# Softmax sums from ScalarE's summing exponential, last norms of three groups on ScalarE, and new order lists, in an eight-graph GNN stack

**Profile.** The page is one execution under the profiler, slowest core; times in us unless marked ns, Lnnn a source line. Parts: engine busy times, 40 slices in busy tenths (PEclk is TensorE's granted clock), DMA queues, the critical chain, the costliest instruction groups (busy, mean ns, idle before and its releaser), DMA issues.

```text
span 102.7 us, 1904 instructions; the slowest of 8 cores (100.3 to 102.7 us)
## 1 busy us (share of the span) xinstructions
PE 91.5 (89%) x586; PEld 83.1 (81%) x586; DVE 76.3 (74%) x274; ACT 56.0 (55%) x142; POOL 56.0 (55%) x104
## 2 busy tenths in 40 slices
PE   5999999999999999999999999997599999999000
PEld 4789899889899999999978689885489899998000
DVE  1444899642796968894588978999949799999950
ACT  5004254645928647564399899976742933434200
POOL 2000004489499999999986344049984530422550
PEclk9999998889999999999999999999999999999975
DMA  2999987810000000000000000000000000021152
GB/s 78 88 74 314 390 245 229 280 55 0 0 0 0 0 6 3 0 0 3 0 6 0 0 0 0 3 0 0 0 0 6 0 0 0 0 102 49 60 148 56
DMA packets 5017, 5.64 MB, mean 55 GB/s; under 512 B 1168, under 2 KB 3728, under 8 KB 5008
## 3 DMA queue, kind: packets, MB, share of 16 engines
q1 hardware_dynamic: 5008, 5.52, 20.2%
HBM read 4.47 MB, written 1.05 MB: 54 GB/s over the span
## 4 chain that ended last, share of the span: by engine, by line
PE 77%; DVE 13%; issue 2%; POOL 2%; POOLq 1%; ACT 1%; DVEq 0%
PE ps L352 16%; PE ps L346 14%; PE ps L476 8%; PE ps L357 7%; PE ps L473 4%; PE ps L428 4%; PE ps L504 4%; PE ps L498 3%; DVE bn L725 3%; PE ps L538 3%; PE ps L553 3%; DVE VY L841 3%; DVE X L744 3%; PE ps L531 3%; PE ps L405 2%
## 5 line engine op out<-in xcount | busy, mean ns | idle before, releaser
L1076 POOL TENSOR_TENSOR vare<-mv,eps 128x2 f32<-128x2 f32 x15 | 3.4, 224 | 19.2 <-DVE mv L729 19.2
L987 ACT ACTIVATE X<-VY,nmr,rstd 128x256 f32<-128x256 f32 x15 | 9.0, 600 | 6.9 <-POOL nmr L1083 6.9
L725 DVE BATCH_NORM_STATS2 bn<-VY 128x6 f32<-128x256 f32 x32 | 12.0, 413 | 0.0
L1080 POOL TENSOR_TENSOR rstd<-vare,neg_half 128x2 f32<-128x2 f32 x15 | 10.7, 710 | 0.0
L922 ACT ACTIVATE r<-ps,b_sb 128x256 f32<-128x256 f32 x16 | 6.6, 472 | 7.1 <-PE ps L346 4.0
L346 PE MATMUL ps<-wuv_hi,FT_hi 128*128 128x256 f32 x32 | 9.6, 299 | 0.0
L744 DVE TENSOR_SCALAR X<-VY,mv,rstd 128x256 f32<-128x256 f32 x17 | 8.7, 514 | 0.8 <-POOL rstd L1072 0.4
L1032 POOL TENSOR_TENSOR HTB<-HT,Binv 128x256 f32<-128x256 f32 x2 | 1.2, 613 | 14.8 <-DVE Binv L659 14.8
L357 PE MATMUL ps<-ones 128*128 128x256 f32 x22 | 7.9, 523 | 1.2 <-DVE ones L590 1.2
L346 PE MATMUL ps<-wuv_hi,FT_lo 128*128 128x256 f32 x32 | 9.0, 281 | 0.0
L346 PE MATMUL ps<-wuv_lo,FT_hi 128*128 128x256 f32 x32 | 9.0, 281 | 0.0
(11 more groups left out here) (144 smaller groups left out, 291.5 us busy)
## 6 DMA issues: line engine op xcount, KB each, us to landing
raw_w<-in_w_t SPq DMA_DIRECT2D x2, 512.0 KB, 8.4
out_x<-X SPq DMA_DIRECT2D x3, 256.0 KB, 2.5
adj_run<-in_adj_t SPq DMA_DIRECT2D x2, 256.0 KB, 5.6
X<-in_x SPq DMA_DIRECT2D x2, 256.0 KB, 7.6
X<-in_x SPq DMA_DIRECT2D x1, 512.0 KB, 8.0
raw_qk_t<-in_wqk_t SPq DMA_DIRECT2D x1, 512.0 KB, 10.0
raw_gat_t<-in_gat_w_t SPq DMA_DIRECT2D x1, 256.0 KB, 10.5
raw_gat<-in_gat_w SPq DMA_DIRECT2D x1, 256.0 KB, 10.2
```

The costliest lines, as they stand in the source:

```text
L725: T.bn_stats(bn6[:, layer, g, q, :], V[:, g, q, :]).then_inc(s_bn[layer], 1)
L987: A(X[:, g, q, :], V[:, g, q, :], ACT.Identity, scale=rstd[:, layer, g, q:q + 1], bias=nmr[:, layer, g, q:q + 1]).then_inc(s_xna[layer], 1)
L1080: P.tensor_tensor(rstd[:, layer, g, :], vare[:, layer, g, :], neg_half[:, 0:G], ALU.pow).then_inc(s_rstd[layer], 1)
```

**Starting point.**

| | before |
|---|---|
| median of 3 runs | 104.36 us (104.3 to 106.0) |
| the profiled execution's own time | 105.06 us |
| its span on the slowest core | 102.7 us |
| spans of the 8 cores | 100.3 to 102.7 us |
| PE / PEld busy | 91.5 (89%) / 83.1 us |
| DVE busy | 76.3 us (74%) |
| ACT / POOL busy | 56.0 / 56.0 us |

**Computes.**

```python
def layernorm(x, eps=1e-5): ...              # over the last axis

# 0: hypergraph convolution, twice, with relu and layer norm between
Dn = 1 / einsum('nce,ne->nc', H, adj[:, 0, :]);  Be = 1 / H.sum(axis=1)
conv = lambda x, W, b: Dn * (H @ (Be * (H.T @ (x @ W.T)))) + b
h = layer_norm(relu(conv(x, W1, b1)), gamma, beta)          # 512 features
x = layernorm(x + (conv(h, W2, b2) + x))
# 1: graph attention, softmax over axis 1 of the masked scores
e = leaky_relu(Wh1 + Wh2.T, 0.2);  att = softmax(where(adj > 0.5, e, -9e15), axis=1)
x = layernorm(x + elu(att @ (x @ W)))
# 2: GCN
x = layernorm(x + tanh(norm(adj) @ (x @ W) + b))
# 3: one softmax over the 128 nodes of each graph
qk = x @ Wqk;  q, k = split(qk);  v = x @ Wv
w = (1 / 16) * mask * einsum('bid,bid->bi', q, adj @ (k * mask))     # 128 numbers per graph
x = layernorm(x + softmax(w, axis=1)[:, :, None] * v)
```

**Patch.**

`p_sum` is gone. `e_col` first runs the exponential over each graph's row in PSUM (128 x 128, the argument already spread by `wrows`) with a running sum into `esum`, and then the exponential of the column as before; `p_of` takes the reciprocal of `esum`. `norm3` of groups 0, 1 and 2 has both graphs on ScalarE. The order lists of all four engines are new: TensorE has 10 `warm` steps for 11, `S_product:0` comes after 5 of them for 7, and one `warm` comes after `hb:1`; on VectorE `mask_of`, `g_parts`, `W2_center`, `px_low`, `degrees`, `smask_cols` and some norms stand elsewhere.

```diff
--- before.py
+++ after.py
@@ -5,38 +5,38 @@
 CORES = 8
 GROUP = 2
 PE_ORDER = """
-    warm:0 warm:1 warm:2 warm:3 warm:4 warm:5 warm:6 S_product:0 warm:7 warm:8 S_product:1 D_rows:0 px:0 warm:9
-    warm:10 D_rows:1 ha:0 px:1 hb:0 g_sum ha:1 ya:0 S_product:2 yb:0 b_sum hb:1 D_rows:2 S_product:3 ss:0 px:2
-    D_rows:3 qk_product ha:2 hb:2 px:3 wa_product py:0 ya:1 yb:1 ss:1 ha:3 hb:3 py:1 x1T:0 ya:2 yb:2 ss:2 wh:0 ya:3
-    py:2 x1T:1 yb:3 ss:3 wh1_rows:0 wh:1 x1T:2 py:3 wh1_rows:1 hp:0 wh:2 x1T:3 wh1_rows:2 hp:1 wh:3 nx:0 wh1_rows:3
-    hp:2 agg:0 nx:1 hp:3 agg:1 nx:2 agg:2 nx:3 z:0 x3T:0 agg:3 u:0 x3T:1 z:1 x3T:2 z:2 wrows:0 u:1 u:2 p_sum:0
-    wrows:1 v:0 p_sum:1 x3T:3 wrows:2 z:3 v:1 u:3 p_sum:2 v:2 wrows:3 v:3 p_sum:3
+    warm:0 warm:1 warm:2 warm:3 warm:4 S_product:0 warm:5 S_product:1 px:0 D_rows:0 warm:6 D_rows:1 warm:7 warm:8
+    ha:0 px:1 hb:0 ha:1 hb:1 g_sum warm:9 S_product:2 ya:0 yb:0 b_sum D_rows:2 ss:0 S_product:3 px:2 qk_product
+    D_rows:3 ha:2 hb:2 wa_product py:0 px:3 ya:1 yb:1 ss:1 x1T:0 ha:3 hb:3 py:1 ya:2 yb:2 ss:2 wh:0 ya:3 py:2
+    wh1_rows:0 x1T:1 yb:3 ss:3 wh:1 x1T:2 wh1_rows:1 py:3 hp:0 wh:2 x1T:3 wh1_rows:2 hp:1 wh:3 nx:0 wh1_rows:3 hp:2
+    agg:0 nx:1 hp:3 agg:1 nx:2 agg:2 nx:3 z:0 x3T:0 agg:3 u:0 x3T:1 z:1 x3T:2 wrows:0 z:2 u:1 u:2 wrows:1 v:0 x3T:3
+    z:3 wrows:2 v:1 u:3 v:2 wrows:3 v:3
 """
 DVE_ORDER = """
-    const HT_of:0 weights_of:0 B_inv:0 HTB_dve:0 HT_of:1 B_inv:1 HTB_dve:1 D_inv:0 D_inv:1 px_scaled PT_of:1 W1_low
-    g_parts px_low:1 HT_of:2 weights_of:1 B_inv:2 W2_center b_parts b2_halved D_inv:2 HT_of:3 B_inv:3 PT_of:2
-    D_inv:3 PT_of:3 h_var:0 px_low:2 PT_first r_high_a:1 y_of:0 r_low_a:1 r_high_b:1 degrees v0:0 mask_of:0
-    r_high_b:2 px_low:3 wa_cols h_var:1 r_high_a:2 norm0:0 r_low_a:2 y_of:1 v0:1 r_high_b:3 r_high_a:3 mask_of:1
-    r_low_a:3 h_var:2 norm0:1 y_of:2 v0:2 h_var:3 e_mask:0 norm0:2 y_of:3 e_rec:0 v0:3 smask_cols e_mask:1 v1_pos:0
-    norm0:3 e_rec:1 v1:0 e_mask:2 norm1:0 v1_pos:1 e_rec:2 v1:1 e_mask:3 v1_pos:2 norm1:1 e_rec:3 v1:2 agg_b:0
+    const HT_of:0 weights_of:0 B_inv:0 HTB_dve:0 HT_of:1 B_inv:1 HTB_dve:1 D_inv:0 D_inv:1 px_scaled PT_of:1
+    mask_of:0 W1_low px_low:1 g_parts HT_of:2 weights_of:1 B_inv:2 HT_of:3 B_inv:3 W2_center b_parts b2_halved
+    D_inv:2 r_high_b:1 PT_of:2 D_inv:3 h_var:0 px_low:2 PT_of:3 PT_first r_high_a:1 y_of:0 r_low_a:1 v0:0 px_low:3
+    norm0:0 degrees r_high_b:2 r_high_a:2 wa_cols h_var:1 y_of:1 r_low_a:2 r_high_b:3 v0:1 r_high_a:3 h_var:2
+    r_low_a:3 mask_of:1 norm0:1 y_of:2 v0:2 e_mask:0 norm0:2 h_var:3 y_of:3 e_rec:0 v0:3 e_mask:1 v1_pos:0 norm0:3
+    e_rec:1 v1:0 e_mask:2 norm1:0 v1_pos:1 e_rec:2 v1:1 e_mask:3 smask_cols v1_pos:2 norm1:1 e_rec:3 v1:2 agg_b:0
     v1_pos:3 norm1:2 v1:3 agg_b:1 v2_stat:0 norm1:3 agg_b:2 norm2:0 v2_stat:1 x3_low:0 v2_stat:2 norm2:1 agg_b:3
-    norm2:2 uz:0 x3_low:1 x3_low:2 v2_stat:3 w_max:0 uz:1 norm2:3 p_of:0 w_max:1 uz:2 v3:0 w_max:2 x3_low:3 p_of:1
-    norm3:0 v3:1 uz:3 p_of:2 norm3:1 w_max:3 v3:2 p_of:3 v3:3 norm3:2 norm3:3
+    norm2:2 uz:0 x3_low:1 w_max:0 x3_low:2 v2_stat:3 uz:1 norm2:3 p_of:0 uz:2 w_max:1 v3:0 x3_low:3 p_of:1 w_max:2
+    v3:1 uz:3 p_of:2 w_max:3 v3:2 p_of:3 v3:3 norm3:3
 """
 ACT_ORDER = """
-    table S_of:0 S_of:1 D_row_copy W1_high r_a:0 px_high:1 r_b:0 r_a:1 r_sq:0 S_of:2 W2_high beta_row adjTm_of:0
-    S_of:3 adjTm_of:1 h_mean2:0 r_b:1 px_high:2 r_sq:1 uv_raw r_b:2 r_a:2 px_high:3 r_sq:2 ATd_of:0 h_mean2:1
-    UV_high r_a:3 ATd_of:1 norm0:0 x1_copy:0 r_b:3 h_mean2:2 adjTm_of:2 adjTm_of:3 r_sq:3 norm0:1 x1_copy:1
-    wh_cols:0 h_mean2:3 score_of:0 norm0:2 e_exp:0 wh_cols:1 ATd_of:2 wh_scaled:0 x1_copy:2 score_of:1 h_exp:0
-    e_exp:1 norm0:3 wh_cols:2 wh_scaled:1 x1_copy:3 score_of:2 h_exp:1 e_exp:2 norm1:0 wh_cols:3 wh_scaled:2
-    nx_copy:0 score_of:3 h_exp:2 e_exp:3 norm1:1 wh_scaled:3 nx_copy:1 h_exp:3 norm1:2 tanh:0 nx_copy:2 tanh:1
-    ATd_of:3 norm1:3 norm2:0 tanh:2 nx_copy:3 x3_high:0 z_of:0 norm2:1 tanh:3 norm2:2 x3_high:1 z_of:1 x3_high:2
-    z_of:2 e_col:0 e_col:1 norm2:3 x3_high:3 z_of:3 norm3:0 e_col:2 norm3:1 e_col:3 norm3:2
+    table S_of:0 S_of:1 D_row_copy W1_high px_high:1 r_b:0 r_a:0 r_sq:0 S_of:2 r_b:1 W2_high r_a:1 beta_row S_of:3
+    h_mean2:0 px_high:2 r_sq:1 r_a:2 uv_raw r_b:2 px_high:3 r_sq:2 norm0:0 adjTm_of:0 adjTm_of:1 h_mean2:1 r_a:3
+    r_b:3 x1_copy:0 UV_high h_mean2:2 r_sq:3 ATd_of:0 norm0:1 wh_cols:0 ATd_of:1 x1_copy:1 score_of:0 adjTm_of:2
+    h_mean2:3 norm0:2 e_exp:0 wh_cols:1 ATd_of:2 wh_scaled:0 x1_copy:2 score_of:1 h_exp:0 e_exp:1 norm0:3 wh_cols:2
+    wh_scaled:1 x1_copy:3 score_of:2 h_exp:1 e_exp:2 norm1:0 wh_cols:3 wh_scaled:2 nx_copy:0 score_of:3 h_exp:2
+    e_exp:3 norm1:1 wh_scaled:3 nx_copy:1 h_exp:3 norm1:2 tanh:0 adjTm_of:3 nx_copy:2 ATd_of:3 tanh:1 norm1:3
+    norm2:0 tanh:2 nx_copy:3 x3_high:0 z_of:0 norm2:1 tanh:3 norm2:2 x3_high:1 z_of:1 x3_high:2 z_of:2 e_col:0
+    norm2:3 e_col:1 x3_high:3 z_of:3 e_col:2 norm3:0 e_col:3 norm3:1 norm3:2
 """
 POOL_ORDER = """
-    identity HTB_of:2 AT_of:0 sq_sum:0 HTB_of:3 W2_low xb_of:0 h_rstd:0 xb_of:1 sq_sum:1 r_low_b:1 deg_rsqrt
-    scale0:0 r_low_b:2 h_rstd:1 xb_of:2 sq_sum:2 AT_of:1 scale0:1 r_low_b:3 h_rstd:2 xb_of:3 sq_sum:3 scale0:2
-    h_rstd:3 UV_low scale0:3 scale1:0 scale1:1 scale1:2 v2:0 scale1:3 scale2:0 v2:1 v2:2 scale2:1 scale2:2 v2:3
+    identity HTB_of:2 sq_sum:0 HTB_of:3 xb_of:0 r_low_b:1 xb_of:1 W2_low h_rstd:0 sq_sum:1 xb_of:2 scale0:0
+    r_low_b:2 h_rstd:1 AT_of:0 deg_rsqrt sq_sum:2 xb_of:3 scale0:1 h_rstd:2 r_low_b:3 sq_sum:3 scale0:2 h_rstd:3
+    AT_of:1 UV_low scale0:3 scale1:0 scale1:1 scale1:2 v2:0 scale1:3 scale2:0 v2:1 v2:2 scale2:1 scale2:2 v2:3
     scale2:3 scale3:0 scale3:1 scale3:2 scale3:3
 """
 
@@ -75,7 +75,7 @@
 
     PLAIN = (0,)
 
-    ON_DVE = (((0,),) * 4,) * 3 + (((0,),) * 3 + ((0, 1),),)
+    ON_DVE = (((0,),) * 4,) * 3 + (((), (), (), (0, 1)),)
 
     HTB_ON_DVE = (0, 1)
 
@@ -272,7 +272,7 @@
 
         s_zps, s_z, s_u, s_v, s_wcol, s_wrow, s_wmax = (sem("s_zps"), sem("s_z"), sem("s_u"), sem("s_v"),
                                                         sem("s_wcol"), sem("s_wrow"), sem("s_wmax"))
-        s_ecol, s_psum, s_prec, s_pcol, s_v3 = sem("s_ecol"), sem("s_psum"), sem("s_prec"), sem("s_pcol"), sem("s_v3")
+        s_ecol, s_erow, s_prec, s_pcol, s_v3 = sem("s_ecol"), sem("s_erow"), sem("s_prec"), sem("s_pcol"), sem("s_v3")
 
         block = ctx.enter_context(nc.Block())
 
@@ -575,12 +575,8 @@
                     nc.tensor.transpose(w_rows_of(g)[:, q, :], wcol[:, g, q:q + 1].to_broadcast([N, N]), ident[:]
                                         ).then_inc(s_wrow, 1)
 
-            def p_sum(g):
-                pe.wait_ge(s_ecol, done(g, G))
-                mm(ps[:, 2 * g + 1, N:N + G], ones[:, 0:N], ecol[:, g, :], start=True, stop=True).then_inc(s_psum, 1)
-
             run((warm, g_sum, b_sum, wa_product, qk_product, S_product, D_rows, px, ha, hb, ya, yb, ss, py, x1T, wh,
-                 wh1_rows, hp, nx, agg, x3T, z, u, v, wrows, p_sum), PE_ORDER)
+                 wh1_rows, hp, nx, agg, x3T, z, u, v, wrows), PE_ORDER)
 
         @block.vector
         def _(dve):
@@ -829,9 +825,10 @@
                 T.reduce_max(nwmax[:, g, :], w_rows_of(g), AX.X, negate=True).then_inc(s_wmax, 1)
 
             def p_of(g):
-                dve.wait_ge(s_psum, done(g))
-                T.reciprocal(prec[:, g, :], ps[:, 2 * g + 1, N:N + G]).then_inc(s_prec, 1)
+                dve.wait_ge(s_erow, done(g, G))
+                T.reciprocal(prec[:, g, :], esum[:, g, :]).then_inc(s_prec, 1)
                 dve.wait_ge(s_prec, done(g))
+                dve.wait_ge(s_ecol, done(g, G))
                 T.tensor_tensor(pcol[:, g, :], ecol[:, g, :], prec[:, g, :], ALU.mult).then_inc(s_pcol, 1)
 
             def v3(g):
@@ -978,6 +975,9 @@
 
             def e_col(g):
                 act.wait_ge(s_wmax, done(g))
+                for q in range(G):
+                    A(score[:, g, q, :], w_rows_of(g)[:, q, :], ACT.Exp, bias=nwmax[:, g, q:q + 1],
+                      accum_out=esum[:, g, q:q + 1]).then_inc(s_erow, 1)
                 for q in range(G):
                     A(ecol[:, g, q:q + 1], wcol[:, g, q:q + 1], ACT.Exp, bias=nwmax[:, g, q:q + 1]).then_inc(s_ecol, 1)
 
```

**Outcome.** The edit cost 1.4% of the run time.

The changed kernel took 105.67 us (median of 4 runs, 105.26 to 106.48) beside 104.33 us for the kernel before (median of 4, 103.89 to 106.0): ratio 1.0145, 95% interval 1.0093 to 1.0198, about 1.5 us slower. The profiled execution took 105.58 us; spans of its cores are 100.5 to 103.5 us.

A forecast was written before the change was run, and what follows sets the result against it. TensorE was taken to bound the kernel from the first products until the last layer, with VectorE bounding about the last 12 us. Sum: 104.36 - 0.2 - 0.6 - 0.3, about 103.3 us, range 102.0 to 104.6.

The forecast's parts named there:

- the head: Start of the kernel: two warm steps fewer bring the first hidden product 0.5 us sooner, one returns later; net gain 0.2 us.
- the tail: Last layer: a norm and three sum products leave the chain, ScalarE's longer exponentials just fit in; gain 0.6 us.
- the middle: One VectorE norm holding the chain 1.44 us, its sibling 0.41; moved timing may keep or lose that; 0.3 us gain.
- The strongest way to the other side: New lists hold up `ya:0` or a norm, TensorE stands still 1.5 to 2 us, row exponentials delay last norms: 106.5 us.

**Why the prediction was wrong.**

It forecast 103.3 us, 1 us faster, out of three terms: 0.2 us gained in the head, 0.6 us in the tail and 0.3 us in the middle. The kernel came out at 105.67 us.

- **The main cause: the new order lists up to the last softmax, 1.9 us.** The prediction held that TensorE bounds the kernel there, without a break in the chain of waits, and put one warm step of 0.4 us as the only cost of regrouping its steps. That step failed. Two kernels show it, both with the changed last layer and with GpSimd's add of layer 2 held back until VectorE's norm is done: with the old early lists it took 0.987 of the time before, with the new ones 1.005. From the first hidden product to the first attention product TensorE needed 42.6 us with the old lists and 44.4 us with the new, for the same products and one warm step. A full row of TensorE doesn't show how near the engines that feed it are to being late: GpSimd was busy 4.8 of every 5 us from 30 to 50 us in the kernel before. The new lists put GpSimd's first xb behind the late halving of b2 (2.06 us idle) and AT_of and W2_low into its full stretch, and the chain of waits moved from TensorE to GpSimd. The chain of before had breaks too, from 54 us on: 3.3 us through VectorE and GpSimd at first.
- **What in those lists costs it is only partly known.** The new lists lose 0.9 us up to the hidden product of group 2 and 1.0 us in the last third of the stretch, ahead of the first attention product. Of the latter, 0.65 us is AT_of (0.64 us of GpSimd): moved into GpSimd's idle time, it gave that back there and lost 0.3 us in the first part, 0.4 us in all. Without the warm step in the full stretch: no gain, as TensorE then waited for VectorE's centered W2. g_sum moved ahead of hb:1: no gain. W2_low moved into GpSimd's idle time: 1.7 us lost, as one of VectorE's b_parts was held beside it (the three took 3.51 us for 1.53). b2 halved sooner: 0.7 us lost. What costs the 0.9 us of the first part stays open.
- **The second cause: the long norm in the middle, 1.0 us.** The prediction saw that one norm on VectorE took 1.44 us for 0.41, called it a matter of timing, and gave 0.3 us of gain for it. It went the other way. The norm of group 0 in layer 2 starts within a tenth of a microsecond of GpSimd's add of group 1. Before, it started 0.09 to 0.10 us ahead, and one core of eight, the one with the smallest lead, was held; after, it is about 0.05 us ahead and held for 1.47 us on all eight, with `z:0` on TensorE waiting 1.2 us behind it. With GpSimd's add made to wait for the norm the changed kernel fell from 1.0145 to 1.005 of before; an unused operation of 0.15 us ahead of that norm in the kernel before made it 1.0 us slower. The Trainium skill, "SBUF — State Buffer", section "Who interferes with whom", says that a VectorE operation in a 2-port mode contends with GpSimd for a shared pair of ports, and that "Whoever issues first gets the shared pair for the whole instruction". The trace agrees on the length of the hold: the norm, started at 74.14 us on one core, ends at 75.61 us, and the first of GpSimd's two adds, 2.62 us together from 74.20 us, at about 75.5 us; on all eight cores the norm ends 0.15 us after that add. On who goes first the recorded starts need a margin (see the last section).
- **The prediction's view was of one core.** It took the long norm from the slowest core and did not ask how many cores have it. One of eight had it, so there was little to win and up to 1.1 us on seven cores to lose.
- **The tail was right, 0.5 us for 0.6.** From `z:0` to the last norm the kernel takes 24.33 us for 24.84. ScalarE's row exponentials take 0.37 us and 0.19 us to read a sum, the way from maximum to exponentials 1.2 us for an estimated 1.4, and the reciprocal of group 3 waits for VectorE's other work as before. The strongest way to the other side, 106.5 us, had named early lists that hold up TensorE behind a norm or `ya:0`, and these exponentials; the early lists cost the time and a norm did hold TensorE, the exponentials cost nothing.
- **The head gave nothing.** With two warm steps fewer ahead of it the first S product was to start about 1.7 us sooner; it starts 0.5 us sooner (median of the cores). The first hidden product was to start 0.5 us sooner and starts no sooner (10.6 us before, 10.7 after): on four cores x had not landed, and TensorE waits up to 1.6 us for it. The forecast's own sum was also off by 0.1 us here: 0.5 less 0.4 is 0.1, not 0.2.

Together, on the median core: +0.1 us up to the first hidden product, +0.7 to the first attention product (against cores of which half waited for W2 and two had a lower clock; +1.7 against the three that had neither), +1.0 for the norm, -0.5 at the end, 1.3 us for a measured 1.5. So the 1.9 us is what the old lists give back in a kernel that loads W2 in time; in the profiled execution of the kernel before, waits for that load and the clock had taken 1.0 us of it already, and the new lists, where `g_sum` comes later, never wait there. Old early lists with the new last layer and the add held back are 1.3% (1.4 us) faster than the kernel before; 0.5 us of that is the tail, and the rest, in which the long norm of some cores of the kernel before has a part, is not split by any run, with an interval of 0.8% on either side.

**What to carry to other kernels.**

A row of nines on one engine does not say that its order list is free: look at the engines that feed it, and if they are nearly as full, treat each move in any list as a move on the critical path. Cut a long stretch at steps that both orders share before judging a move: here one move won 0.4 us in one part and lost as much in another, and the total showed nothing. Before trusting a stalled operation as a gain to be had, look at that operation on every core, and at how far its start lies from the neighbour that holds it up; where it is a tenth of a microsecond, force the order with a wait rather than leave it to the lists. Change the lists of one stage at a time, since here the last layer's part was worth 0.5 us and the early part lost 1.9 us in the same edit.

**What the runs showed of the hardware.**

A VectorE norm (128x256, SBUF to SBUF, 0.40 us) ran freely where its recorded start was 94 to 103 ns ahead of a GpSimd add of two SBUF tiles (seven cores of the kernel before). It was held at 91 ns (one core of that kernel, 1.51 us), at 47 to 54 ns (eight cores of the changed kernel, 1.47 us) and at 18 to 33 ns (eight cores with the small reciprocal ahead of it, 1.44 us), each time until 0.15 us after the end of the first add. So in these runs a recorded lead of up to 91 ns did not mean that VectorE went first. A VectorE operation with two SBUF inputs (one of the three b_parts) was held in a like way: it took 2.47 us beside a GpSimd operation of 2.53 us that had started 0.34 us sooner, and 0.48 us elsewhere.
